# Output projections of an axial transformer regrouped into 128 and 64 rows, on one core

## What was changed

The attention's output is held as a chunk of 128 rows and a tail of 64, the tails of a group's two tiles one below the other. The products that write it go to four column groups of the array in turn. The projection's bias becomes an addition on GpSimd. The projections of a step run in one burst ahead of the queries' and keys' products, and their tails with those products' tails. Turned rows go to other banks (S0, X1), the weights of a space group's first tile are turned behind the queries and keys, some exponentials and copies of ScalarE move, and the weights of the projections and of the MLP are loaded by ScalarE's queue in the time steps 5 to 10 of their own layer instead of SyncE's in steps 0 to 3.

```diff
+def pair_rows(t, p):
+    row = p * 2 * DH if p < 4 else t * QROWS + (p - 4) * 2 * DH
+    return slice(row, row + 2 * DH)
...
         # weights_v_space
-                for c in range(2):
-                    for j in range(3):
-                        p = 3 * c + j
+                for s in range(SSEQ):
+                    for p in range(PAIRS):
                         pair = 2 * quad_at(t, p // 2) + p % 2
-                        o = ps[32 * j:32 * j + 32, O_SPACE + c * P:O_SPACE + (c + 1) * P]
-                        for s in range(SSEQ):
-                            mm = pe.matmul(o[:, s * L:(s + 1) * L], vs[g.u][:, t, s, p, :],
-                                           pts[:, pair, s * L:(s + 1) * L], start=True, stop=True)
+                        at = O_SPACE + (p // 4) * P + s * L
+                        mm = pe.matmul(ps[pair_rows(t, p), at:at + L], vs[g.u][:, t, s, p, :],
+                                       pts[:, pair, s * L:(s + 1) * L], start=True, stop=True)
...
         # weights_v_time
-                for t in range(GT):
-                    for c in range(2):
-                        for e in range(2):
-                            for j in range(3):
...
+                for four in ([(0, p) for p in range(4)], [(1, p) for p in range(4)],
+                             [(t, p) for t in range(GT) for p in (4, 5)]):
+                    for e in range(2):
+                        for t, p in four:
...
-            def out_projection(kind, g, src, dst):
-                for t in range(GT):
-                    for c in range(2):
-                        rows = CH + 1 - c
-                        mm = pe.matmul(bank(dst, t * D, (t + 1) * D), src[0:rows, c, t * P:(t + 1) * P],
-                                       wo[kind][0:rows, c, :], start=(c == 0), stop=(c == 1))
+            def proj_main(kind, g, fresh):
+                if kind == "t":
+                    pe.wait_ge(s_wb, (g.l + 1) * (16 * WB_DMAS))
+                    pe.wait_ge(s_ostage[g.u], (g.l * (GROUPS // 2) + g.half + 1) * (16 * STAGE_DMAS))
+                    if g.c != 0:
+                        pe.wait_ge(res["t"], g.N)
+                    else:
+                        pe.wait_ge(v_cp, g.l * LAYER_ATT + GROUPS - 2)
+                else:
+                    pe.wait_ge(o_cp, g.tile(GT - 1) + 1)
+                    if g.c != 0:
+                        pe.wait_ge(gelu_done, g.N)
+                    else:
+                        pe.wait_ge(res["t"], g.N + 5)
+                src = (ostage if kind == "t" else os_)[g.u]
+                for t in range(GT):
+                    pe.matmul(proj_bank(kind, t), src[:, t * P:(t + 1) * P], wo[kind][:, :], start=fresh, stop=False,
+                              skip_group_check=True)
+            def proj_tail(kind, g):
+                src = (ostage if kind == "t" else os_)[g.u]
+                for t in range(GT):
+                    mm = pe.matmul(proj_bank(kind, t), src[half(t), GTOK:GTOK + P], wo_tail[kind][half(t), :],
+                                   start=False, stop=True, skip_group_check=True)
+                mm.then_inc(wo_mm[kind], 1)
...
         # TensorE's step
-                if s.mlp:
-                    out_projection_space(s.mlp)
+                with_rows = s.mlp and not s.alone
                 if s.prev_proj:
-                    turn_space(s.prev_proj)
-                if s.old_s and s.mlp:
-                    turn_weights(s.old, 0, s.end_row)
+                    turn_space(s.prev_proj, s.now)
+                if with_rows:
+                    proj_main("s", s.mlp, True)
+                if s.proj:
+                    proj_main("t", s.proj, not with_rows)
                 if s.new:
                     qk_main(s.new)
                     if s.new.apart:
                         v_main(s.new, True)
+                if s.proj:
+                    proj_tail("t", s.proj)
+                if with_rows:
+                    proj_tail("s", s.mlp)
+                if s.new:
                     qk_tail(s.new)
                     if s.new.apart:
                         v_tail(s.new)
-                if s.proj and not s.mlp:
-                    out_projection_time(s.proj)
+                if s.old_s and s.mlp:
+                    turn_weights(s.old, 0, s.end_row)
...
         # ScalarE
             def out_copy_space(g, t):
...
-                o = ps[0:CH, O_SPACE:O_SPACE + 2 * P].rearrange("p (c q) -> p c q", c=2)
-                act.copy(os_[g.u][0:CH, :, t * P:(t + 1) * P], o).then_inc(o_cp, 1)
+                act.copy(os_[g.u][:, t * P:(t + 1) * P], ps[:, O_SPACE:O_SPACE + P])
+                act.copy(os_[g.u][half(t), GTOK:GTOK + P], ps[half(t), O_SPACE + P:O_SPACE + 2 * P]).then_inc(o_cp, 1)
...
         # GpSimd
+            def out_bias(kind, g):
...
+                r = h[:, bass.ds(g.n * GT, GT), :]
+                pool.tensor_tensor(r, r, bo[kind][:, :].rearrange("p (o d) -> p o d", o=1).to_broadcast([P, GT, D]),
+                                   ALU.add).then_inc(bo_done[kind], 1)
```

More of the change, by code:

```diff
@@ L138, in __init__, with exp_behind @@
         self.old2_t = self.of(self.old2, "t")
-        soon = not self.mlp and not (self.new_s and self.new.c >= 2)
+        soon = not (self.mlp and self.now_s) and not (self.new_s and self.new.c >= 2)
         beside = self.new and not self.new.apart
+        self.k = k
         self.closing = self.mlp and not self.now_s
+        self.alone = self.closing and not self.old_s
         self.v_soon, self.v_late = beside and soon, beside and not soon
+    @staticmethod
+    def exp_behind(k):
+        return GROUPS - 3 <= k < GROUPS + 2
     @staticmethod
@@ L232, in build @@
         wv_tail = {k: sb(f"wv_tail_{k}", [P, D]) for k in "ts"}
-        wo = {k: sb(f"wo_{k}", [P, 2, D]) for k in "ts"}
+        wo = {k: sb(f"wo_{k}", [P, D]) for k in "ts"}
+        wo_tail = {k: sb(f"wo_tail_{k}", [P, D]) for k in "ts"}
+        bo = {k: sb(f"bo_{k}", [P, D]) for k in "ts"}
         w1 = sb("w1", [P, FFW])
@@ L330, in load_qkv, with set_apart @@
             load_split(queue, v, l, wv[kind], wv_tail[kind], 0, 0, D, done)
+        def set_apart(queue, g, seqs):
+            queue.wait_ge(ptc_done, g.N + 1)
+            apart(queue)
+            if g.has(1):
+                queue.wait_ge(av_mm, g.tile(0))
+            else:
+                queue.wait_ge(s_const, 2)
+            apart(queue)
+            for s in seqs:
+                rows = slice(s * T, (s + 1) * T)
+                queue.dma_start(ptt[rows, s, :], pr[g.u][1][rows, :]).then_inc(s_ptt, 16)
         def opening_bank(c):
@@ L359, in _, with load_weights @@
                 sp.dma_start(b1[:, :, :], w["b1"].rearrange("l (m p) -> p l m", p=P)).then_inc(s_b1, 16)
[L361 to L376, removed]
+            def load_weights(s):
+                if s.now_s and s.now.c == 2:
                     l = s.now.l
@@ L437, in stage_space @@
                     apart(sp)
[L438 to L452, removed]
+                tokens = ot_all[:, :, bass.ds(g.n * GTOK, GTOK)]
+                sp.dma_start(ostage[g.u][:, 0:GTOK], tokens[:, 0, :]).then_inc(s_ostage[g.u], 16)
+                for t in range(GT):
+                    sp.dma_start(ostage[g.u][half(t), GTOK:GTOK + P], tokens[half(0), 1, t * P:(t + 1) * P])\
+                      .then_inc(s_ostage[g.u], 16)
             def step(s):
@@ L526, in turn_end_alone, with turn_mlp, turn_space @@
                 turn("t", g, Y0)
-            def turn_mlp(g):
+            def turn_mlp(g, new, closing):
                 pe.wait_ge(xnd["2"], g.N + 1)
-                turn("2", g, Y0)
-            def turn_space(g):
+                if not new:
+                    pe.wait_ge(v_cp, LAYERS * LAYER_ATT)
+                else:
+                    pe.wait_ge(v_cp if closing else qk_cp, new.att + 1)
+                turn("2", g, X1)
+            def turn_space(g, now):
                 pe.wait_ge(xnd["s"], g.N + 1)
-                turn("s", g, Y1)
+                pe.wait_ge(sub_done, now.tile(0))
+                turn("s", g, S0)
             def source(g):
@@ L547, in qk_main @@
                     pe.wait_ge(v_cp, g.att)
+                if g.kind == "t" and g.c in (2, 3) and not g.first:
+                    pe.wait_ge(x_cp["t"], g.l * GROUPS + GROUPS - 5 + g.c)
                 for m in range(3):
@@ L576, in v_tail, with scores_ready, scores_time @@
                 mm.then_inc(v_mm, 1)
-            def scores_ready(g):
+            def scores_ready(g, prev_proj):
+                if prev_proj:
+                    pe.wait_ge(x_cp["s"], prev_proj.N + 1)
                 pe.wait_ge(kbd_done, g.att + 1)
                 pe.wait_ge(qk_cp, g.att + 1)
-            def scores_time(g):
-                scores_ready(g)
+            def scores_time(g, prev_proj):
+                scores_ready(g, prev_proj)
+                if g.c in (1, 2) and not g.first:
+                    pe.wait_ge(gelu_done, g.l * GROUPS - 2 + g.c)
```

(91 more changed lines are left out.)

128 lines of the change are left out of this document (55 added, 73 removed).

## The program it belongs to

```python
def block(h, p):                         # 12 heads of 16, D = 192, hidden width 768
    h = h + axial_attn(layer_norm(h), Wq_t, Wk_t, Wv_t, Wo_t, bo_t, 'time')    # over the 32 times
    h = h + axial_attn(layer_norm(h), Wq_s, Wk_s, Wv_s, Wo_s, bo_s, 'space')   # over the 64 places
    return h + gelu(layer_norm(h) @ W1 + b1) @ W2 + b2
# axial_attn: softmax(q k^T / 4) v, heads side by side, then @ Wo + bo
x = x + scan(block, group_norm(x), four layers)
```

## Where the time went without the edit

| what | value |
|---|---|
| time, median of 3 | 2010.52 us |
| the profiled execution's own time | 2007.53 us |
| its span in the profile | 2005.8 us |
| TensorE busy (PE) | 1806.5 us, 90% |
| ScalarE busy (ACT) | 1263.9 us, 63% |
| VectorE busy (DVE) | 1235.2 us, 62% |
| GpSimd busy (POOL) | 723.4 us, 36% |
| chain that ended last | PE 71%, DVE 7%, ACT 7%, issue 5%, POOL 4%, DMA 4%, SPq 3% |
| TensorE's mean granted clock | 0.965 of full |

### One profiled run, no edit

One profiled execution on the slowest core, in us unless ns is written; L12 is line 12 of the kernel. 1 busy time (PEld: TensorE's weight loads), 2 busy tenths in 40 slices (PEclk: granted clock), 3 DMA queues, 4 the chain that ended last, 5 costly groups with the idle time before them and its releaser, 6 DMA issues.

```text
span 2005.8 us, 57925 instructions
## 1 busy us (share of the span) xinstructions
PE 1806.5 (90%) x22080; PEld 1577.5 (79%) x22080; DVE 1235.2 (62%) x2536; ACT 1263.9 (63%) x3140; POOL 723.4 (36%) x1373
## 2 busy tenths in 40 slices
PE   5688899999878889999978889999987888999997
PEld 3577688988767679898967767998887776888886
DVE  4656667776435666777634566777653566676752
ACT  2455577777545567787744556878764555777772
POOL 4566223232236532323225633233222662232320
PEclk9799999999889999999989999999998999999999
DMA  5133100000023300000103320000001323000100
GB/s 119 32 85 81 45 9 13 10 6 19 14 71 88 79 24 9 14 9 2 28 17 95 93 53 13 10 10 10 6 24 41 101 74 94 9 14 9 41 13 17
DMA packets 82802, 75.46 MB, mean 38 GB/s; under 512 B 21072, under 2 KB 73304, under 8 KB 82520
## 3 DMA queue, kind: packets, MB, share of 16 engines
q1 hardware_dynamic: 82520, 71.65, 13.5%
HBM read 18.13 MB, written 3.15 MB: 11 GB/s over the span
## 4 chain that ended last, share of the span: by engine, by line
PE 71%; DVE 7%; ACT 7%; issue 5%; POOL 4%; DMA 4%; SPq 3%; ACTq 0%; DVEq 0%; POOLq 0%
PE ps L718 13%; PE ps L700 9%; PE ps L662 8%; PE ps L600 6%; PE ps L550 6%; PE ps L706 5%; PE ps L621 4%; PE ps L556 4%; PE ps L635 3%; PE ps L654 3%; SPq L452 3%; PE ps L569 3%; PE ps L497 2%; DMA ptt<-p 2%; POOL kbd L1248 2%
## 5 line engine op out<-in xcount | busy, mean ns | idle before, releaser
L1248 POOL TENSOR_SCALAR kbd<-k,mask 128x256 f32<-128x256 f32 (+1 forms) x1024 | 413.2, 425 | 286.5 <-ACT q L1071 286.4
L718 PE MATMUL ps<-w,gt 128*128 128x192 f32 x1536 | 273.7, 336 | 6.8 <-ACT ot_all L1111 4.7
L718 PEld LDWEIGHTS ps<-w,gt 128*128 128x128 f32 x1536 | 255.0, 194 | 13.6 <-ACT ot_all L1111 5.5
L892 DVE TENSOR_TENSOR h<-h,ps 128x384 f32<-128x384 f32 x192 | 105.7, 551 | 256.9 <-PE ps L718 177.1
L927 DVE TENSOR_REDUCE sm<-p 128x12 f32<-128x768 f32 (+1 forms) x192 | 182.4, 950 | 129.3 <-ACT p L1095 129.1
L908 DVE TENSOR_REDUCE mx<-ps 128x12 f32<-128x768 f32 (+1 forms) x192 | 181.8, 947 | 118.1 <-PE ps L600 117.6
L1095 ACT ACTIVATE p<-p 128x768 f32<-128x768 f32 x192 | 156.4, 839 | 113.0 <-DVE p L919 112.1
L1239 POOL TENSOR_TENSOR rstd_t<-ve_t,mhalf 128x2 f32<-128x2 f32 x64 | 44.9, 702 | 505.0 <-DVE ve_t L863 505.0
L700 PEld LDWEIGHTS ps<-x,w 128*128 128x128 f32 x1536 | 180.9, 196 | 38.4 <-ACT x L1055 34.6
L700 PE MATMUL ps<-x,w 128*128 128x128 f32 x1536 | 193.3, 284 | 13.3 <-ACT x L1055 13.3
L600 PE MATMUL ps<-kbd,q 64*32 64x128 f32 (+1 forms) x4608 | 201.4, 316 | 4.1 <-DVE p L919 3.5
(11 more groups left out here) (98 smaller groups left out, 3545.9 us busy)
## 6 DMA issues: line engine op xcount, KB each, us to landing
ptt<-p SPq DMA_DIRECT2D x256, 96.0 KB
ostage<-ot_all SPq DMA_DIRECT2D x64, 192.0 KB, 2.6
stage<-xt_all SPq DMA_DIRECT2D x64, 128.0 KB, 2.0
stage<-xt_all SPq DMA_DIRECT2D x128, 32.0 KB, 1.9
h<-in_x SPq DMA_DIRECT2D x8, 384.0 KB, 6.1
xt_all<-in_x SPq DMA_DIRECT2D x1, 3072.0 KB, 12.5
out<-h SPq DMA_DIRECT2D x16, 192.0 KB, 2.0
w<-in_L_conv_W SPq DMA_DIRECT2D x4, 576.0 KB
```

What stands on the lines that cost most here:

```text
L718: mm = pe.matmul(bank(O0, t * D, (t + 1) * D), gt[g.u][:, m, t * P:(t + 1) * P], w2[:, m, :], start=(m == 0), stop=(m == MT - 1))
L1248: ins = pool.tensor_scalar(kb[:, j, :], k[:, :], mask[:, j:j + 1], 0.0, ALU.mult, ALU.add)
```

## Forecast, written ahead of the run

The prediction took TensorE to bound the kernel where the change acts. Savings of 67, 32 and 11 us made 110 us, four fifths of it (88 us) reaching the end: 2010.5 - 88 gives 1922 us, range 1885 to 1968 us.

## Measured

Slower: a run takes 5.4% more time than it did.

The changed kernel takes 2113.56 us (median of 4 runs, 2109.06 to 2125.37) against 2007.33 us (4 runs, 2001.14 to 2015.61): 1.0542 times the time before, 95% interval 1.0511 to 1.0573. It is slower by 106 us. The forecast was 1922 us, with 1885 to 1968 us as its range.

The account below looks back on a forecast made before the run.

Parts of the forecast that it names:

- What bounds the kernel: From 750 to 900 us TensorE is busy for 150.00 of 150.00 us; ScalarE, VectorE and GpSimd have room.
- 110 us less work on TensorE: Sum of TensorE time saved: output projections 67 us, time attention's output 32 us, space attention's output 11 us.
- the forecast 32: Time attention's output, 128.7 us: four column groups instead of three, 8 rounds become 6, saving a quarter, 32 us.
- 4.7 of 11: Space attention's output, 87.6 us: same change, products short, so half of a quarter saved, 11 us.
- 67 had been forecast: Output projections: 0.52 us less than 1.50 us a call, two calls for each of 64 groups, 67 us.
- Four fifths of it, 88 us, reach the end: Of the 110 us of TensorE time, 88 us shorten the kernel; additions elsewhere lengthen chains where TensorE already waits.
- The reordered hand-over, the other banks and the moved loads, taken as zero: Later exponentials, other banks, weights loaded earlier: may win or lose a few microseconds a layer, counted as zero.
- The strongest way to the other side: Bias additions and score banks put GpSimd and ScalarE on each space step's path: 128 us lost, 2029 us.
- 20 to 30 had been counted: ScalarE's second copy for each space tile and third for each time group add some 20 to 30 us.

## Review

### Why the forecast was wrong

The forecast was 1922 us, 88 us less than before; the change made the kernel 106 us slower.

**What bounds the kernel.** Said: TensorE, busy 150.00 of 150.00 us in the middle of a layer. That was true of the kernel before, and it led to the mistake: a TensorE that never waits shows that its neighbours are in time, not how much time they have left. The order of products was what hid their chains. The MLP's normalised rows had 2.3 us to spare before the change and 0.2 us after it.

**110 us less work on TensorE.** The direction was right and the size was not: its busy time fell by 38.2 us (1806.5 to 1768.3). The time attention's output gave 23.6 us of the forecast 32, the space attention's output 4.7 of 11. Four column groups instead of three saved nearly a quarter only on the longer products: a time call (products of 128 columns) went from 1.95 to 1.52 us in the timeline, 22%, a space call (64 columns) from 0.68 to 0.65. The two projections of a steady step went on the chain from 2.81 to 2.15 us; over 64 steps that is 42 us, where 67 had been forecast. Half of that miss is that 1.50 us was a time projection's price and a space projection cost 1.31; the rest is that the two projections' tails took 0.85 us and not twice 0.33.

**Four fifths of it, 88 us, reach the end.** This step failed: next to nothing did. In the time stage TensorE does not set the pace: on the chain a step there is the issue of four transfers of 96 KB, their landing (2.15 us) and the product behind it. That product fell from 1.98 to 1.56 us, some 15 us over the 36 steps of groups 4 to 12. With the weights loaded where they had been before, these steps took 257.1 us against 259.6, so only 2.5 us arrived and the rest was waited for. A steady space step had 2.3 us of slack behind its projection and lost it (below). Taking the three losses below back by what each gave in its own run, the changed kernel would stand at 2013.8 us, an estimate, which is still no better than the 2007.3 us before.

**The reordered hand-over, the other banks and the moved loads, taken as zero.** This is the step that decided the outcome, and the main cause of the slowdown lies in it: the regrouping that came with the new layout (order, banks, loads) cost some 100 us. The prediction gave no reason for its zero, and it called the loads earlier, while they moved later: from the steps 0 to 3 of the time stage to its steps 5 to 10. Between the 88 us forecast as won and the 106 us lost lie 194 us; this step is about half of them, and the saving that did not arrive is the other half. The regrouping costs in three places, each shown by a run that altered it alone or nearly so.

1. *Loads in the time steps.* The weights of projections and MLP went into the steps that are paced by the landing of the four `ptt` transfers. With a load under way they landed in 3.21 to 6.05 us in the steps of one layer, instead of 2.15. With the loads back in the first steps of the layer the kernel took 2077.27 us, 36.3 us less, and TensorE's wait for that transfer fell from 47.7 to 17.2 us. The Trainium skill, page "DMA: Bandwidth & Descriptors", section "Queues, rings and completion order", says that each of the 16 DMA engines serves the queues it has work for in turn, packet by packet, and that SyncE's and ScalarE's queues run on the same 16. By that rule a second queue gives no second road, and the trace agrees: the transfers on SyncE's queue landed late beside loads on ScalarE's (6.05 us at worst).
2. *The score bank.* In the hand-over the turned rows wrote to S0, so they waited for the softmax subtraction of the group at work, and the next scores waited for their copy. With these rows in Y1, and both tiles of the projection in Y0 with a semaphore wait between their tails, the kernel took 2085.16 us, 28.4 us less. The hand-over fell from 201.0 to 171.8 us, and its mean granted clock rose from 0.84 to between 0.92 and 0.96, so a part of the 29 us is products that run faster where TensorE waits less.
3. *The burst.* The projections' tails stood behind the queries' and keys' products. So the space projection ended late, and the chain from it (residual, statistics, rsqrt, normalisation, 3.9 us) had 4.15 us until its result was wanted, where a chain of 4.0 us had 6.3 us before; the time projection, which had filled 1.4 us of that stretch, had moved in front of it. The turn of the first tile's weights behind the keys' products fills it in part, at the price of a 1.08 us wait in each of 60 steps. With that turn put ahead of the queries and keys alone, the kernel took 2205.24 us; with the turn and the tails ahead, 2078.47 us, and the space steps 1020.4 us instead of 1063.3.

The three savings are 36.3, 28.4 and 35.1 us, 99.8 us together, of the 106 us lost. The three were not run together in one kernel, so that they add up is not shown. The first two were run together, beside the turn put ahead, and gave 74.4 us (64.7 us as a sum), with a spread of some 30 us in each of the kernels compared.

Why the regrouping hangs on the layout: two tails side by side sit in different row halves of the array. The Trainium skill, page "PSUM — Partial Sum Buffer", section "PSUM bank collisions raise a hardware error", says that two products from different row tiles must not write one bank at a time, and that two engines must not touch one bank and quadrant at a time. So a projection takes both Y0 and Y1; with both of a step's projections in the same two banks the second one must be finished before VectorE may read the first, which makes the burst, and the turned rows must go elsewhere, which takes S0 and X1. That this is why the change was ordered so is argued from its code. No run here shows a collision. What a single bank costs is measured: with the layout alone and a semaphore wait between the tails a projection call took 2.02 us instead of 1.41 us and the kernel 2116.96 us.

**The strongest way to the other side.** It named bias additions on GpSimd and the score banks, with 2 us lost in each of 64 space steps, 2029 us in all. The score banks were right, but they cost in the hand-over and not beside the MLP. The biases and second copies cost the steady step nothing visible, though ScalarE's busy time grew by 39.6 us where 20 to 30 had been counted: in the kernel with the layout alone, the two projection calls explain 1.21 of the 1.25 us by which it grew. In that kernel's hand-over the bias additions do show: VectorE's normalisation took 0.91 us instead of 0.38, and TensorE waited 15.0 us for its rows instead of 4.6.

**What stays open.** With the turn and the tails ahead a steady step is still 20.43 us and not below the 20.39 of before, with TensorE busy 20.04 of them; 0.39 us is the wait for X1. How much of the hand-over's 202.5 us in the layout-alone kernel comes from the biases, and how much from the lower clock there (0.75 to 0.89 instead of 0.92 to 0.96), was not tried. Whether the loads would have cost less in the same steps on SyncE's queue was not tried either. Nor was it told apart how much of the 18.3 us won at the layers' ends belongs to which part.

### What to carry to other kernels

Before moving or shortening products on an engine that never waits, list for each chain on the other engines when it starts and when its result is wanted, and what products lie between; here 6.3 us of products covered a chain of 4.0 us, and the change left 4.15. A layout that makes two row halves work side by side takes two PSUM banks for each result, or a wait between the halves, as here: price the banks, and what they displace, with the product. A stage paced by the landing of its own transfers is no place for bulk loads, and another queue did not keep them apart here. Where a saving lies in a stage with another limit, count it as zero until a row of that stage says otherwise.

### What the runs showed of the hardware

- Four column groups instead of three took 22% off 48 products of 128 columns (1.95 to 1.52 us) but only 4% off 24 products of 64 columns (0.68 to 0.65 us).
- A semaphore wait between two products of the same engine cost 0.84 us with the loss of overlap: 1.17 instead of 0.33 us for the pair.
- Waits of TensorE are paid twice where the clock falls: with waits of some 2 us a step, the next one ran at a granted clock of 0.93 and its products took 21.29 instead of 19.76 us.
- VectorE's normalisation slows when GpSimd's bias additions run beside it. Groups by line, the kernel before and the changed one:

```profile
L876 DVE TENSOR_SCALAR xn_s<-h,mv_s,rstd_s 128x192 f32<-128x192 f32 x128 | 42.3, 373 | 7.0 <-POOL rstd_s L1239 6.8
```

```profile
L882 DVE TENSOR_SCALAR xn_s<-h,mv_s,rstd_s 128x192 f32<-128x192 f32 x128 | 75.8, 631 | 10.7 <-POOL rstd_s L1281 10.7
```

In the layout-alone kernel two of them took 2.29 us while two bias additions of 0.99 us each ran on GpSimd; the first of the two took 2.00 us of it, to the end of the second addition, and the other 0.37:

```profile
713.47 2.29 DVE L890 TENSOR_SCALAR xn_s<-h,mv_s,rstd_s 128x192 f32<-128x192 f32 x2
```

```profile
713.41 0.99 POOL L1287 TENSOR_TENSOR h<-h,bo_t 128x384 f32<-128x384 f32 x1
714.36 0.99 POOL L1287 TENSOR_TENSOR h<-h,bo_s 128x384 f32<-128x384 f32 x1
```

The Trainium skill, page "SBUF — State Buffer", section "SBUF: two separate sides", says that the two engines share one pair of ports, which is locked and not split: a VectorE instruction in a two-port mode, or one with two SBUF inputs against a GpSimd instruction that reads SBUF, and the GpSimd instruction exclude each other, and whichever starts first keeps the ports to its end. The trace agrees for this normalisation, which stood still for both additions (2.00 against 0.37 us); no row here shows in which mode it ran.
